# Feed-forward loop of a graph network layer: the transposes of the next step stand one by one among the products of this step

**Profile.** The page is one execution under the profiler, slowest core; times in us unless marked ns, Lnnn a source line. Parts: engine busy times, 40 slices in busy tenths (PEclk is TensorE's granted clock), DMA queues, the critical chain, the costliest instruction groups (busy, mean ns, idle before and its releaser), DMA issues.

```text
span 4770.1 us, 94405 instructions
## 1 busy us (share of the span) xinstructions
PE 4179.7 (88%) x28680; PEld 3782.5 (79%) x28680; DVE 3745.0 (79%) x7288; ACT 3524.1 (74%) x5199; POOL 3224.7 (68%) x3713
## 2 busy tenths in 40 slices
PE   0477776899999989999998999998999999888887
PEld 0254544799999979999988999997899999888887
DVE  4355555788888978888887888887888888888887
ACT  3222211788888878888887888887888889888887
POOL 2455544678878867888876888887777786444443
PEclk9789888899999999999999999999999999999999
DMA  6433333222222232222232222223222221100000
GB/s 205 129 101 100 101 96 106 58 71 72 73 71 74 72 102 73 71 73 74 72 90 84 72 72 72 72 73 105 70 71 71 71 72 53 45 1 1 1 1 22
DMA packets 223608, 347.30 MB, mean 73 GB/s; under 512 B 76886, under 2 KB 162107, under 8 KB 223131
## 3 DMA queue, kind: packets, MB, share of 16 engines
q0 software_dynamic: 82496, 224.47, 16.3%
q1 hardware_dynamic: 136598, 112.81, 8.0%
q10 hardware_dynamic: 4037, 3.95, 0.3%
HBM read 304.74 MB, written 36.35 MB: 72 GB/s over the span
## 4 chain that ended last, share of the span: by engine, by line
PE 62%; DVE 16%; issue 8%; ACT 4%; another core or an unknown queue 3%; SPq 2%; POOL 2%; DMA 2%; DVEq 0%; ACTq 0%; POOLq 0%
PE MM L1367 34%; PE AGG L1254 11%; PE TR L1359 11%; DVE st L1109 4%; DVE T L1141 4%; PE XB L1266 3%; DVE v_low L1154 3%; ACT T L749 2%; PE MM L1290 2%; POOL gat L531 1%; SPq L394 1%; DVE hot L993 1%; PE XB L1260 1%; DVE k_ss L1010 1%
## 5 line engine op out<-in xcount | busy, mean ns | idle before, releaser
L531 POOL DMA_INDIRECT gat<-xn_d,src_cur x1700 | 1691.0, 995 | 721.7 <-issue 463.9
L1367 PE MATMUL MM<-w_high,v_high 128*125 128x256 f32 x5040 | 1468.5, 291 | 0.0
L1367 PE MATMUL MM<-w_low,v_high 128*125 128x256 f32 x5040 | 1420.0, 282 | 0.0
L1367 PE MATMUL MM<-w_high,v_low 128*125 128x256 f32 x5040 | 1419.1, 282 | 0.0
L1141 DVE SCALAR_TENSOR_TENSOR T<-T,MM 125x1024 f32<-125x1024 f32 x725 | 884.3, 1220 | 473.7 <-ACT T L749 460.3
L764 ACT ACTIVATE T<-T,sh,rs 125x256 f32<-125x256 f32 x2102 | 1109.6, 593 | 26.8 <-DVE sh L1119 22.9
L1109 DVE BATCH_NORM_STATS2 st<-T 125x6 f32<-125x512 f32 x1500 | 989.1, 701 | 31.8 <-issue 30.9
L1254 PE MATMUL AGG<-gat,hot 128*125 128x256 f32 x3400 | 875.3, 390 | 123.4 <-DVE hot L993 68.5
L1359 PE MATMUL TR<-ident,T 125*128 125x125 f32 x6040 | 785.8, 273 | 189.9 <-DVE v_low L1154 133.4
L496 POOL TENSOR_TENSOR rs<-ve,minus_half 125x4 f32<-125x4 f32 x755 | 785.8, 1041 | 235.5 <-DVE ve L1114 223.8
L1367 PEld LDWEIGHTS MM<-w_high,v_high 128*125 128x125 f32 x5040 | 943.0, 187 | 0.0
(11 more groups left out here) (176 smaller groups left out, 2965.5 us busy)
## 6 DMA issues: line engine op xcount, KB each, us to landing
gat<-xn_d,src_cur POOLq DMA_INDIRECT x1700
k_x<-xn_d SPq DMA_DIRECT2D x100, 125.0 KB
g_u<-gen_d SPq DMA_DIRECT2D x100, 125.0 KB
g_x<-in_x SPq DMA_DIRECT2D x100, 125.0 KB
out_rows<-x_cur SPq DMA_DIRECT2D x25, 500.0 KB
a_x<-in_x SPq DMA_DIRECT2D x24, 512.0 KB, 5.3
xn_d<-a_n SPq DMA_DIRECT2D x24, 512.0 KB, 3.9
x_n<-xn_d SPq DMA_DIRECT2D x80, 125.0 KB
```

The costliest lines, as they stand in the source:

```text
L531: pool.indirect_dma_start(gat[c][:], None, xn_d, bass.IndirectOffsetOnAxis(ap=src_cur[e][:, c:c + 1], axis=0)).then_inc(S(f"gathered{c}"), 16)
L1367: last = mm(MM[b][0:R, t // 2, t % 2 * D:(t % 2 + 1) * D], rows_, w, start=k == 0, stop=k == len(products) - 1)
```

**Starting point.**

| what | value |
|---|---|
| measured, median of 3 | 4760.36 us |
| profiled execution: its own time | 4771.92 us |
| profiled execution: span | 4770.1 us |
| mean granted clock of TensorE | 0.967 |
| TensorE matmul (PE) busy | 4179.7 us, 88% |
| VectorE (DVE) busy | 3745.0 us, 79% |
| ScalarE (ACT) busy | 3524.1 us, 74% |
| GpSimd (POOL) busy | 3224.7 us, 68% |

**Computes.**

```python
edge_index = jnp.stack([src, dst])
xn = _layernorm(x, axis=-1)
x = x + _L0_gnn_ref(xn, edge_index, edge_weight, L0_gnn_weight) + _L0_mix_ref(xn[None], ...)[0]
# _L0_gnn_ref: relu(segment_sum((xn @ weight)[src] * edge_weight[:, None], dst)); 200,000 edges
# _L0_mix_ref: linear attention with 4 heads over all the nodes

def step(h, _):                       # _L0_ffn_ref: 30 times, W is 256 x 256
    h = h + 0.01 * jnp.tanh(h)
    h = h * jax.nn.sigmoid(h)
    h = _layernorm(h, ln_w, ln_b)
    h = jnp.einsum('bsc,dc->bsd', h, W) + b
    return (h, None)
x = x + scan(step, _layernorm(x, axis=-1), length=30)
```

**Modification.** The block of eight transposes in front of the products is gone. The transposes of the next quad now stand one behind each of the first eight products of this quad step (two behind each of the first four in a plain fp32 step). What TensorE waits for is the same except for the place: the wait for the normalised next quad stands behind the first product, and the waits for v_low, for the copy of TR and for the use of MM stand ahead of it. The number, operands and results of the transposes and products are the same.

```diff
-            def f_transpose(n, q, lows):
-
-                if lows is not None:
-                    pe.wait_ge(S("low_ready"), lows)
-                    pe.wait_ge(S("transposed_copied"), n)
+            def f_transpose(q, k):
+
+                t, h = k // 2, k % 2
+                at = k % 4 * R
+                return tp(TR[:, t // 2, at:at + R], T[q][0:R, t, h * 128:(h + 1) * 128], ident[0:R, 0:R])
+
+            def f_normed(n):
                 pe.wait_ge(S("normed"), n + 1)
                 pe.wait_ge(S("normed_by_pool"), n + 1)
-                quad_transpose(q, "transposed")
-
-            def f_multiply(n, b, outs, low):
+
+            def f_step(n, b, outs, low, ahead):
 
                 if low is not None:
                     pe.wait_ge(S("low_ready"), low)
...
                     pe.wait_ge(S("u_done"), n + (QUADS - 1))
-                if low is None:
-                    quad_multiply(b, ((v_full[b], w_plus),), "multiplied")
-                else:
-                    quad_multiply(b, ((v_high[b], w_high), (v_high[b], w_low), (v_low[b], w_high)), "multiplied")
-
-            f_transpose(0, 0, None)
+                parts = ((v_full[b], w_plus),) if low is None else ((v_high[b], w_high), (v_high[b], w_low), (v_low[b], w_high))
+                each = 2 if low is None else 1
+                done = 0
+                for t in range(QT):
+                    products = [(rows_[:, t // 2, (t * 2 + h) % 4 * R:((t * 2 + h) % 4 + 1) * R], w[:, h, :]) for h in range(2) for rows_, w in parts]
+                    for k, (rows_, w) in enumerate(products):
+                        last = mm(MM[b][0:R, t // 2, t % 2 * D:(t % 2 + 1) * D], rows_, w, start=k == 0, stop=k == len(products) - 1)
+                        if t == QT - 1 and k == len(products) - 1:
+                            last.then_inc(S("multiplied"), 1)
+                        if ahead is not None and done < 2 * QT:
+                            if done == 0:
+                                f_normed(n + 1)
+                            for _ in range(each):
+                                moved = f_transpose(ahead, done)
+                                done += 1
+                            if done == 2 * QT:
+                                moved.then_inc(S("transposed"), 1)
+
+            f_normed(0)
+            for k in range(2 * QT):
+                first_moved = f_transpose(0, k)
+            first_moved.then_inc(S("transposed"), 1)
...
-                    if not (last and s + 1 >= SLOTS):
-                        f_transpose(n + 1, (s + 1) % QUADS, splits(t, s, xx))
-                    f_multiply(n, b, r * QUADS + (s - 2) - (SLOTS - QUADS) + 1 if last and s - 2 >= SLOTS - QUADS else None,
-                               splits(t, s, xx) if is_split(s, xx) else None)
+                    f_step(n, b, r * QUADS + (s - 2) - (SLOTS - QUADS) + 1 if last and s - 2 >= SLOTS - QUADS else None,
+                           splits(t, s, xx) if is_split(s, xx) else None, (s + 1) % QUADS if not (last and s + 1 >= SLOTS) else None)
```

**Effect.** Slower: a run takes 1.6% more time than it did.

The changed kernel takes 4839.66 us (median of 8 runs, 4821.21 to 4852.64) against 4762.52 us before (8 runs, 4755.51 to 4773.52), a ratio of 1.0162 (95% interval 1.014 to 1.0183): 77 us slower. The profiled execution has a span of 4829.7 us against 4770.1 us; in it the first stages ran some 14 us faster than in the profiled execution before (the first copy of TR in the loop by L772 begins at 869.2 us against 883.5 us), so that the loop itself is longer by about 74 us.

The account below looks back on a forecast made before the run. TensorE was taken to bound the middle rounds, the ring through ScalarE and VectorE the last. Lateness of 0.05 us over 750 steps added 37 us, eased waits gave back at most a few: 4795 us, range 4735 to 4970 us.

Parts of the forecast that it names:

- TensorE bounds the middle rounds and its work stays: Middle rounds: TensorE is busy for 587 of 600 us; no transpose or product is removed, so its own work stays.
- No price of changing between fp32 and fp32r: TensorE's quad step: the first product is merely recorded as longer, 0.36 against 0.28 us, so no alternation cost was forecast.
- the feared 0.08 us per return to a product: Slow side, 630 split steps: seven more returns from transpose to product in each add 350 us, for 5110 us; slower overall 0.6.
- The last transpose ends 0.95 us later: Quad step: eight pairs of 0.12 and 0.107 us move the last transpose's end from 0.85 to 1.8 us.
- v_low is ready 4.2 us into the step, which lies under the 4.5 us of a last-round step, so little changes there: Last round: v_low at 4.2 us fits under a step of 4.5 us, so little changes.
- ScalarE starts the norm and tanh later too, and most steps hide it: Middle quad steps: slack shrinks from 1.3 to 0.3 us; estimated 0.05 us a step over 750 steps, 37 us.
- The waits for the normed quad give back a few us: Start of a quad step: these waits, now behind one product, give back at most a few us.
- On the fast side, alternation eases the weight loads or the waits: Back-to-back weight loads or step-start waits eased, 0.08 us in each of 750 steps, giving 4700 us; faster overall 0.2.

**Why the prediction was right in its direction and wrong in its size.**

The main cause of the 77 us (4839.66 against 4762.52 us, ratio 1.0162) is that the eight transposes end later in the quad step, so that ScalarE's copy v_high, VectorE's v_low, and behind the copy the norm and tanh, all come later. With the transposes as one block behind the eighth product, so as late as in the changed kernel but without any alternation between transposes and products, the kernel took 4811.66 us against 4754.12 us, ratio 1.0116 (1.0097 to 1.0136): 57 us. Put behind the twelfth product the same block made it 4975.97 us, ratio 1.0469; behind the first product, 4777.9 us, ratio 1.006. So the loss has three parts. 24 us come with the block behind the first product, where the waits for v_low and for the use of MM already stand ahead of a product and the last transpose already ends 0.25 us later; these two were not parted. 34 us come from moving the block on to the eighth product, with nothing else changed but that the wait for the normalised quad moves with it. The remaining 20 us or so, between the block behind the eighth product and the change, go with the alternation; in the traces of these two the first four rounds differ by 9 us in all and the last one by another 9 us. A rival for this last part is that the wait for the normalised quad stands behind the first product in the changed kernel and behind the eighth there; but in the changed kernel TensorE waited only 19.4 us at the transposes in all, 15.0 of them once, as in the other kernel (15.1), so it can explain about 4 us at most.

- **TensorE bounds the middle rounds and its work stays.** The number of operations stayed and so did the granted clock of 0.99, but in 3000 us of the middle rounds TensorE did 20119 matmuls after against 20461 before. So work that stays the same didn't keep the time: the other engines' lateness reached TensorE.
- **No price of changing between fp32 and fp32r.** This step failed, by a small amount. Neither the feared 0.08 us per return to a product nor zero was right. In the changed kernel's trace six pairs of a transpose and a product take 1.38 us, 0.230 us a pair:

```profile
1117.69 0.36 PE L1420 MATMUL MM<-w_high,v_low 128*125 128x256 f32 x1
1117.89 0.27 PE L1399 MATMUL TR<-ident,T 125*128 125x125 f32 x1
...
1119.07 0.36 PE L1420 MATMUL MM<-w_high,v_low 128*125 128x256 f32 x1
1119.28 0.28 PE L1420 MATMUL MM<-w_high,v_high 128*125 128x256 f32 x1
1119.39 0.28 PE L1420 MATMUL MM<-w_low,v_high 128*125 128x256 f32 x1
```

  A product among products takes 0.118 us (from start to start in long rows of them) and a transpose in a block 0.107 us, together 0.225 us. Some 5 ns a pair, 0.04 us a split step (one with 24 products), is about 25 us in 630 of them if every step pays it; the difference of the two ratios, 1.0162 and 1.0116, is 22 us. Whole split steps of the middle rounds show the same: from the last AGG product ahead of the step to its last product, the median of some 450 steps is 3.798 us before, 3.800 us with the block behind the eighth product, 3.816 us with two transposes behind each of the first four products, and 3.840 us in the changed kernel. The longer first record (0.36 us) was a matter of when a product is recorded to start, as the prediction said: in the changed kernel each product behind a transpose has it, and the pairs are still only 5 ns slower. The Trainium skill says that TensorE pulls weight loads ahead of matmuls in flight, while matmuls stay in order (TensorE: Matmul & The Clock Gate, Step-by-step: what each phase is for); that the two kinds alternate for only 5 ns a pair fits it, though no run here shows the pulling ahead by itself.
- **The last transpose ends 0.95 us later.** Nearly right: measured in the last round from the end of v_low, which the step waits for, it moved from 1.11 to 2.23 us, 1.12 us.
- **v_low is ready 4.2 us into the step, which lies under the 4.5 us of a last-round step, so little changes there.** This step failed. The way round, from v_low's end over the first product, the pairs and v_high to v_low's next end, adds up to 4.55 us (2.23 us to the last transpose, 0.08 us of handing over, 1.01 us, 0.02 us and 1.21 us). The 4.2 us left out that after a wait TensorE starts 0.12 us late and takes 0.38 us to its first transpose, not 0.12 us in all. The step had taken 8.93 / 2 = 4.47 us before, so this ring is no longer hidden under it, and the last round lost 23 us, where next to nothing was forecast.
- **ScalarE starts the norm and tanh later too, and most steps hide it.** The mechanism was named, and its term was mis-sized: the prediction put 0.05 us a step, 37 us in all, and the change cost 77 us in 750 steps, 0.10 us a step, 0.08 of them without any alternation. The 0.05 was worked out from no row. ScalarE had waited 205 us in the whole run for products before tanh, and waits 1.4 us now: tanh no longer begins when the products end, but after the copy and the norm. In the last round the ring over the norm and tanh takes 9.14 us for two steps, where the ring before took 8.93 us: 0.21 us in 75 such rings is 16 of the 23 us. The Trainium skill states that ScalarE's queue is strictly first in, first out (TensorE: Matmul & The Clock Gate, Architectural detail: the array is 16× 32×32, not 1× 128×128). The trace agrees: while the copy waited 484.1 us for transposes (112.7 us before), the waits of the norm behind it fell from 26.8 to 3.2 us, as what it needs was there by the time its turn came.
- **The waits for the normed quad give back a few us.** They gave back nothing that can be seen; the wait for v_low that now stands ahead of the first product costs instead. With the block behind the first product, the time from v_low's end to the products' end in the last round was 4.11 us against 3.99 us before.
- **On the fast side, alternation eases the weight loads or the waits.** Nothing of it showed: the pairs are slower, not faster.

What stays open: in the middle rounds both ways are seen in the chain, the one over the norm and tanh and the one straight from v_high to v_low, and how the loss is shared between them wasn't settled. With the norm ahead of the copy in the first four rounds both kernels became slower by 6 to 7% (5089.22 and 5062.18 us against 4765.8 us), because the copy then stood behind a norm that waited for its shift. Also open are some 15 of the 24 us of the block behind the first product: in its trace the last round is 10 us longer and the other rounds are not longer at all, but the traced execution (4764.14 us) was the fastest of four.

**What to carry to other kernels.**

Work that the same engine has to do anyway isn't free to move: ask when its result is needed. Here eight transposes with two engines and a second pass waiting behind them stood best in front. The first 1.07 us of lateness cost 57 us in 750 steps, 0.08 us a step, the new order of the waits included; the next 0.49 us cost 164 us, and in the last round, which has no other work, nearly all of it was paid in every step (0.44 us). When such a ring is set against the length of a step, add up the whole way round with the restart after a wait, and look at what else stands in an in-order queue behind the operation that will wait.

**What the runs showed of the hardware.**

- Alternating an fp32 transpose (125 columns) with an fp32r product (256 columns) costs TensorE about 5 ns a pair: 0.230 us against 0.107 + 0.118 us. As one block among the products, the eight transposes cost nothing of the kind: a split step takes 3.800 us against 3.798 us with the block in front, and 3.840 us with all eight apart.
- The recorded length of a matmul says little of its cost: fp32r products are 0.36 us long behind a transpose and 0.28 us behind another product, while what each adds to a row of them is about 0.12 us in both places.
- After a wait for v_low, the first product followed v_low's end by 0.12 us and the transpose behind it by another 0.38 us; when transposes stood first, they followed by 0.04 us and the block of eight took 1.07 us, where it takes 0.86 us behind a product.
- Lateness grew out of proportion: with the last transpose at 2.67 in place of 2.18 us after v_low, the loss went from 57 to 222 us. In the last round this is the ring of one step (5.00 us) overtaking that of two steps (9.14 us in the changed kernel, 4.57 a step).
